# Scores and transposed scores issued in turn behind one wait, in three of four attention layers

### Which function is being tuned?

```python
x = x + _L0_xattn_ref(_layernorm(x, axis=-1), ctx_1024, _lenS2, ...)   # then an expert FFN
x = x + _L1_xattn_ref(_layernorm(x, axis=-1), ctx_1024, ctx_1024, ...) # then a quantized FFN
x = x + _L2_xattn_ref(...)                                             # masked; then a soft tree
x = x + _L3_xattn_ref(_layernorm(x, axis=-1), ctx_1024, ...)           # then a channel mix
...
# every attention, with biases left out
q = split_heads(query @ Wq) / sqrt(8); k = split_heads(ctx @ Wk); v = split_heads(ctx @ Wv)
probs = softmax(einsum('bhqd,bhkd->bhqk', q, k), axis=-1)
out = einsum('bhqk,bhkd->bhqd', probs, v)
```

### What does the change do?

In layers 0, 1 and 3 a new function issues both sets of matmuls behind both waits: for each j two of the scores of the round ahead, then two of the transposed scores of this round. The semaphore for the scores is raised by the last score. In layer 2 and in a layer's last round the two sets stay one behind the other. The wait for the next group's stacks is moved ahead of the wait for the maximum.

```diff
+                def scores_and_shifted(n, u, par, u_ahead, par_ahead):
+
+                    pe.wait_ge(maxed, STEPS * n + u + 1)
+                    wait(pe, exps, STEPS * n + u)
+                    apart(pe, C)
+                    for j in range(PART):
+                        for gg in range(2):
+                            last = score(u_ahead, par_ahead, gg, j)
+                        if j == PART - 1:
+                            last.then_inc(scores, 1)
+                        for gg in range(2):
+                            shift(u, par, gg, j)
...
-                        if u + 1 < STEPS:
-                            pe.wait_ge(maxed, STEPS * n + u + 1)
-                            scores_of(u + 1, par)
-                        elif not last_group:
-                            pe.wait_ge(maxed, STEPS * n + u + 1)
+                        if u + 1 == STEPS and not last_group:
                             stacks_ready(n + 1)
-                            scores_of(0, 1 - par)
-                        shifted_scores(n, u, par)
+                        if u + 1 == STEPS and last_group:
+                            shifted_scores(n, u, par)
+                        else:
+                            ahead, par_ahead = (u + 1, par) if u + 1 < STEPS else (0, 1 - par)
+                            if masked == "mask":
+                                pe.wait_ge(maxed, STEPS * n + u + 1)
+                                scores_of(ahead, par_ahead)
+                                shifted_scores(n, u, par)
+                            else:
+                                scores_and_shifted(n, u, par, ahead, par_ahead)
```

### What did one profiled run look like?

One profiled execution on the slowest core, in us unless ns is written; L12 is line 12 of the kernel. 1 busy time (PEld: TensorE's weight loads), 2 busy tenths in 40 slices (PEclk: granted clock), 3 DMA queues, 4 the chain that ended last, 5 costly groups with the idle time before them and its releaser, 6 DMA issues. The chain is left out here.

```text
span 2584.4 us, 88350 instructions
## 1 busy us (share of the span) xinstructions
PE 2181.2 (84%) x33817; PEld 1611.8 (62%) x33819; DVE 1770.1 (68%) x3809; ACT 1654.4 (64%) x2424; POOL 634.6 (25%) x692
## 2 busy tenths in 40 slices
PE   2899997999999999997999835499899676999976
PEld 1677764776666666774777612267677564777755
DVE  5677776776767666774777778655555585677778
ACT  1667667888787787884666536655556563777742
POOL 2333330000000000004434212433333155343415
PEclk7899998999999999997999966589999897999989
DMA  5111111000000000001111000011111000111101
GB/s 210 56 51 47 47 48 34 2 2 2 2 1 2 2 2 2 2 1 49 57 55 63 33 0 1 13 53 51 51 49 53 2 0 21 61 55 55 63 14 53
DMA packets 79590, 88.10 MB, mean 34 GB/s; under 512 B 9584, under 2 KB 75120, under 8 KB 78320
## 3 DMA queue, kind: packets, MB, share of 16 engines
q1 hardware_dynamic: 79344, 84.40, 9.4%
HBM read 15.16 MB, written 4.19 MB: 7 GB/s over the span
## 5 line engine op out<-in xcount | busy, mean ns | idle before, releaser
L702 DVE TENSOR_REDUCE att_top<-bank 128x8 bf16<-128x960 f32 x512 | 591.2, 1155 | 418.7 <-PE bank L419 258.5
L646 ACT ACTIVATE att_probs<-bank 120x1024 f32<-120x1024 f32 x384 | 393.2, 1024 | 256.0 <-PE bank L480 256.0
L1105 DVE SCALAR_TENSOR_TENSOR moe_h_part<-moe_hid,moe_h_part 128x1024 f16<-128x1024 f32 x256 | 311.5, 1224 | 213.8 <-ACT moe_h_part L1021 213.3
L959 PEld LDWEIGHTS bank<-moe_w_part,moe_h_part 128*128 128x128 f16 x6144 | 356.8, 98 | 60.6 <-DVE moe_h_part L1105 29.6
L959 PE MATMUL bank<-moe_w_part,moe_h_part 128*128 128x128 f16 x6144 | 370.8, 220 | 26.2 <-DVE moe_h_part L1105 22.5
L1012 ACT ACTIVATE moe_hid<-bank 128x512 f32<-128x512 f32 x512 | 295.7, 595 | 125.1 <-PE bank L948 119.0
L948 PE MATMUL bank<-moe_x_part,moe_w_part 128*128 128x512 f16 x1536 | 361.1, 385 | 14.5 <-issue 13.1
L480 PE MATMUL bank<-neg_ident,att_top 128*128 128x128 bf16 x4096 | 323.2, 223 | 0.0
L494 PE MATMUL bank<-att_probs,att_v_pad 120*32 120x128 f32 x8192 | 280.8, 278 | 2.6 <-issue 1.7
L1021 ACT ACTIVATE moe_h_part<-moe_hid 128x1024 f16<-128x1024 f32 x256 | 270.1, 1055 | 4.1
L480 PEld LDWEIGHTS bank<-neg_ident,att_top 128*128 128x128 bf16 x4096 | 234.5, 99 | 54.5 <-issue 2.9
(11 more groups left out here) (223 smaller groups left out, 3396.8 us busy)
## 6 DMA issues: line engine op xcount, KB each, us to landing
att_q_stack<-att_q_part SPq DMA_DIRECT2D x256, 128.0 KB, 2.1
att_k_stack<-att_k_part SPq DMA_DIRECT2D x256, 120.0 KB, 2.1
x_res<-in_x SPq DMA_DIRECT2D x4, 1024.0 KB, 8.3
out<-x_res SPq DMA_DIRECT2D x16, 256.0 KB, 2.0
ctxT<-in_ctx SPq DMA_DIRECT2D x2, 1920.0 KB, 22.0
pack_sb<-in_pack SPq DMA_DIRECT2D x1, 2123.0 KB, 15.9
w_sb<-in_w SPq DMA_DIRECT2D x1, 2048.0 KB, 28.4
moe_w<-in_w SPq DMA_DIRECT2D x8, 256.0 KB, 4.1
```

Source lines behind the costliest of these rows:

```text
L646: last = a.activation(o, i, ACT.Exp, scale=LIFT ** -2)
L702: v.tensor_reduce(top[u % 2][:], S[:, :, 0:GK].rearrange("p g (j k) -> p g j k", j=PART), AX.X, ALU.max)\
L959: last = t.matmul(Y[e % 2][:, b * D:(b + 1) * D], h_part[e % 2][:, h, c, b * P:(b + 1) * P], w2_part[:, e, w, c, :], start=c == 0 and k == ...
L1105: return v.scalar_tensor_tensor(out=out, in0=full, scalar=lift, in1=hi, op0=ALU.mult, op1=ALU.subtract)
```

### How long did it take before?

| what | value |
|---|---|
| median of 3 runs | 2596.4 us (2587.85 to 2600.54) |
| the profiled execution's own time | 2586.11 us |
| its span in the trace | 2584.4 us |
| granted TensorE clock, mean over the span | 0.924 of full speed |
| PE, busy | 2181.2 us (84%) |
| VectorE (DVE), busy | 1770.1 us (68%) |
| ScalarE (ACT), busy | 1654.4 us (64%) |
| L702, maximum of the scores, DVE x512 | 591.2 us, mean 1155 ns |
| L646, exponential of layers 1 to 3, ACT x384 | 393.2 us, mean 1024 ns |
| L644, exponential of layer 0, ACT x128 | 154.1 us, mean 1204 ns |
| L419, scores, PE x4096 | 200.1 us, mean 216 ns |
| L426, transposed scores, PE x4096 | 207.2 us, mean 218 ns |
| L480, tops subtracted, PE x4096 | 323.2 us, mean 223 ns |

### Did it help?

Change in run time: +0.3%.

The changed kernel takes 2602.8 us (median of 22 runs, 2599.3 to 2605.6) beside 2593.5 us of the kernel before (22 runs, 2586.4 to 2605.0). The ratio is 1.003 with a 95% interval of 1.002 to 1.004: slower by 0.3%. The profiled execution took 2601.9 us.

A forecast was written before the change was run, and what follows sets the result against it. It took rounds to be bound by a loop through one PSUM tile: exponential, transposed scores, subtraction, next exponential. Some 200 of 384 rounds losing 0.03 us add 6 us, 0.2%, giving 2602 us, from 2580 to 2618.

The forecast's parts named there:

- a small loss: Layers 0, 1 and 3: some 200 of 384 rounds lose 0.03 us each, 6 us more, 0.2%.
- A round is bound by the loop exponential, transposed scores, subtraction, exponential.: Layers 0, 1 and 3: a loop through one PSUM tile bounds each round; exponentials start 2.15 us apart in layer 3.
- Eight more matmuls in the loop cost 0.03 us.: Exponential-bound rounds: all sixteen matmuls and the drain take 0.36 us against 0.33 us for eight, since pairs run side by side.
- The scores issued ahead of the wait cost the loop nothing, so holding them back gains nothing.: TensorE: plain scores issued 0.27 us ahead fill waiting time; holding them back removes one wait and no matmul.
- The maxima may start later, because VectorE has room.: VectorE in the rounds: maxima start up to 0.27 us later, but the loop leaves room for that.
- the way that was named for a slower kernel: Later scores make the maximum arrive last: a quarter of rounds lose 0.25 us, 24 us, 2620 us; slower by over 0.5%: 0.24.

### Why the forecast hit the number and missed the mechanism

The forecast was 2602 us, 6 us above the 2596.4 us it started from, and 2602.8 was measured. That is luck: a small loss was forecast in three layers that gained, and the real loss came from a layer that the forecast left out.

The main cause of the measured outcome is the place of layer 2's loop among TensorE's instructions. The new order has 102 instructions less ahead of it. Its body of 2,069 instructions is fetched again on each pass, and after the change TensorE stops a second time, for 2.96 us, a few instructions behind the loop's branch. There the next packet of instructions starts only 4.1 to 5.1 us after the branch, where in the kernel before it starts 1.0 to 1.1 us after it. Layer 2 went from 340.3 to 364.8 us, while layers 0, 1 and 3 became 10.4 us shorter together. This was shown by moving the loop without changing an instruction in it. With 102 instructions put back where TensorE waits anyway, the changed kernel took 0.9946 of the time before (0.9929 to 0.9962) and its layer 2 took 338.9 us. With 154 put ahead of layer 2 in the kernel before, so that its loop lies 256 instructions behind its place in the changed kernel, layer 2 took 361.0 us. Exchanging layer 2's two waits alone changed nothing (1.0004, 0.9991 to 1.0017).

Step by step:

- *A round is bound by the loop exponential, transposed scores, subtraction, exponential.* Right for layer 1, where the rounds were 2.16 us in the median before and are 2.12 us now. It is not the whole account for the other two: in layer 3 every second round is longer than this loop (2.30 us before, 2.28 after), and in layer 0 the median round rose from 2.47 to 2.51 us although the layer became 2.1 us shorter. What else binds those rounds stays open.
- *Eight more matmuls in the loop cost 0.03 us.* Wrong, and the step that failed first. The prediction held 0.36 us for all sixteen matmuls against 0.33 us for the eight transposed scores. But the 0.36 us was read from the first score to the subtraction, and the 0.33 us from the first transposed score. In the changed kernel the subtraction starts 0.33 us after the first transposed score, as before, and 0.34 us after the first of all sixteen. Sixteen matmuls on four row groups take almost as long as eight on two. The Trainium skill, page "TensorEngine Tiling (Array Packing)", section "Key Properties", says that different tiles load and multiply in parallel; the trace agrees.
- *The scores issued ahead of the wait cost the loop nothing, so holding them back gains nothing.* Wrong in what it led to. From the end of the exponential to the subtraction it was 0.476 us in the median of layer 1's rounds and is now 0.437: the loop became 0.04 us shorter per round, where 0.03 us more was forecast. In one round of layer 3 before, the instruction that waits for the exponential was recorded 0.038 us after the exponential's end, lasted 0.051 us, and the weight load came 0.026 us behind it. After, one instruction waits for the maximum and the exponential; it is already under way when the exponential ends, and the first weight load, now that of a score, comes 0.069 us after that end; before, that of a transposed score came 0.115 us after it. The first transposed score started 0.145 us after the end in the kernel before, and 0.109 us after it in the changed kernel. With one wait, but all eight scores issued ahead of the transposed ones, it started 0.131 us after it. So the one wait gives some of the 0.036 us, and issuing the two sets in turn the rest. Why the one wait is answered sooner is not shown.
- *The maxima may start later, because VectorE has room.* Right: in the median of layer 1's rounds they start 0.61 us after the exponential's end instead of 0.41, and the rounds still got shorter. So the way that was named for a slower kernel, the maximum arriving last, did not happen.
- *What was not looked at.* The forecast summed only layers 0, 1 and 3. The kernel before already had stops of 3.0 to 3.5 us marked "issue" in layer 2, one at each of the five times that the loop goes back. Any change in the number of TensorE's instructions ahead of that loop may move them.

What stays open: why the kernel before itself ranges over 19 us, and with it how much the new order gains; what the third short stop of 0.8 us in layer 2 depends on beyond the loop's place; and whether a body just short enough to be kept would have no stop at all, which wasn't tried.

### What carries over to other kernels?

When a kernel has a hardware loop with a long body, look in the trace for idle time marked "issue" behind its branch, and for packets in the instruction queue while it runs. If both are there, an edit elsewhere can make that loop faster or slower, so compare stage by stage before judging the edit, and move the loop alone to tell the two apart. Where the instructions stand around a wait can shorten a loop that looks bound by the engines' work: here one wait for two semaphores, and the two sets of matmuls issued in turn behind it, took 0.04 us off a loop of 2.16 us.

### What did the runs show of the hardware?

- A branch back to the start of a loop took 0.2 us with a body of up to 1,557 instructions and 3.3 to 4.4 us with bodies of 2,069 and 2,072.
- Behind the stops at the loop's start a lower clock was granted, in four of the five passes before the change and in all five after it. The granted clock (the last column but two) around the stops after the change; 0.50 is the lower level, 1.2 GHz. It is already granted during the second stop, and stays through the first 3 us of new work:

```profile
1756.00:1764.00 8.00, 7.15 (x171) 5.30 (x165) 4.90 (x10) 4.67 (x8) 0.00 (x0) 1.00 0.02 3
1764.00:1767.50 3.50, 0.30 (x1) 0.00 (x0) 0.17 (x1) 0.66 (x1) 2.06 (x3) 0.98 0.02 5
1767.50:1770.80 3.30, 0.28 (x2) 0.14 (x3) 0.00 (x0) 0.00 (x0) 1.36 (x2) 0.50 0.25 76
1770.80:1774.00 3.20, 3.19 (x49) 2.64 (x52) 1.45 (x2) 0.94 (x1) 0.00 (x0) 0.50 0.27 86
1774.00:1778.00 4.00, 4.00 (x111) 2.82 (x104) 1.90 (x5) 2.35 (x5) 0.00 (x0) 0.98 0.00 0
```

Before the change, in the pass shown above, it was 1.00 until the new work began, and the first 4 us of that work had 0.64:

```profile
1772.00:1776.00 4.00, 3.98 (x79) 3.09 (x83) 1.45 (x2) 1.02 (x1) 1.12 (x1) 0.64 0.39 127
```

Over the middle of layer 2's loop the clock was 0.97 before and 0.92 after. A slower clock may thus have a part in layer 2's loss; how large a part was not measured. First before, then after:

```profile
1720.00:1980.00 260.00, 240.50 (x5788) 187.95 (x5784) 152.19 (x288) 153.56 (x241) 86.75 (x96) 0.97 0.16 50
```

```profile
1720.00:1980.00 260.00, 221.18 (x5191) 168.85 (x5179) 136.74 (x257) 138.23 (x216) 79.65 (x88) 0.92 0.14 46
```

- A lone semaphore increment on TensorE is recorded with 0.051 us, but a row of them goes at 0.151 us each; 102 of them took 15.4 us.
- Matmuls on different row groups start in another order than they were issued in: with eight scores issued ahead of eight transposed scores the records alternate in pairs, without any edit that asks for it.
